# A wavelet front end moved from matrix products to passes along the free axis

## The edit

A partition now holds 8 rows by 128 columns of one image, two images to a group: the 64 blocks of an image fill 64 partitions. All three Haar levels, rows and columns, forward and back, are additions and subtractions along the free axis on GpSimd and VectorE; the last column merge is folded into the attention weights and `own_features`. Four transfers from SBUF to SBUF per image, in pieces of 512 bytes, put the merged image into token order, and two more gather the core's own rows. The maps are used as differences of two outputs against the first, so that a level has two products in place of three for its softmax. The mean is removed by the weights (`fold`), the variance comes from `bn_stats`, and ScalarE takes over the issue of the input transfers. `Y`, `Z`, `ROWS`, `MAP` and `MEAN` disappear from TensorE's list, `xt_hi` and `xt_lo` have two buffers, and all job lists have a new order. The host lays out images and maps by block, per core.

```diff
-TOK_GROUPS = ((0, 2), (2, 3), (5, 3), (8, 2), (10, 3), (13, 3))
+GROUPS = IMAGES // 2
+BLOCK = 8
+LEVEL_SIZES = {1: (4, 64), 2: (2, 32), 3: (1, 16)}
+X_RING = 8
+XT_RING = 2
+HEAD_ROWS = 6
...
-        def haar(eng, name, n):
-            lo1, lo2, step_done, ready = haar_lows[name]
...
+        def split_columns(eng, src, half):
+            pairs = src.rearrange("p r (c two) -> p two r c", two=2)
+            eng.tensor_tensor(half[:, 0], pairs[:, 0], pairs[:, 1], ALU.add)
+            return eng.tensor_tensor(half[:, 1], pairs[:, 0], pairs[:, 1], ALU.subtract)
+        def split_rows(eng, half, dst):
+            pairs = half.rearrange("p s (r two) c -> p s two r c", two=2)
+            eng.tensor_tensor(dst[:, :, 0], pairs[:, :, 0], pairs[:, :, 1], ALU.add)
+            return eng.tensor_tensor(dst[:, :, 1], pairs[:, :, 0], pairs[:, :, 1], ALU.subtract)
+        def merge_rows(eng, src, dst):
+            pairs = dst.rearrange("p s (r two) c -> p s two r c", two=2)
+            eng.tensor_tensor(pairs[:, :, 0], src[:, :, 0], src[:, :, 1], ALU.add)
+            return eng.tensor_tensor(pairs[:, :, 1], src[:, :, 0], src[:, :, 1], ALU.subtract)
+        def merge_columns(eng, half, dst):
+            pairs = dst.rearrange("p r (c two) -> p two r c", two=2)
+            eng.tensor_tensor(pairs[:, 0], half[:, 0], half[:, 1], ALU.add)
+            return eng.tensor_tensor(pairs[:, 1], half[:, 0], half[:, 1], ALU.subtract)
...
-            def gather_own(n):
-                g = back_group(n)
-                first = (n - BACK_GROUPS[g][0]) * OWN
...
+            def turn_image(n):
+                g, part = n // 2, n % 2
+                if part == 0:
+                    image_merged(sp, g)
+                if n >= X_RING:
+                    full(sp, "TX", n - X_RING)
+                for i in range(TILES):
+                    for c in range(CHUNKS):
+                        first = (part * CHUNKS + c) * BLOCKS + i * (P // BLOCK)
+                        sp.dma_start(xr[:, n % X_RING, i, c * P:(c + 1) * P],
+                                     xin[first:first + P // BLOCK, g].rearrange("p (r c) -> p r c", c=P))\
+                            .then_inc(turned[n % X_RING], 16)
+                back = back_group(n)
+                rows = (n - BACK_GROUPS[back][0]) * OWN
+                for c in range(CHUNKS):
+                    first = (part * CHUNKS + c) * BLOCKS
+                    sp.dma_start(own[rows:rows + OWN, back, c * P:(c + 1) * P],
+                                 xin[first:first + BLOCKS:CORES, g].rearrange("p (r c) -> p r c", c=P))\
+                        .then_inc(own_in[back], 16)
...
-            def scale_bands(n):
-                at = n % YH_RING
...
-            def keep_std(n):
-                at = n % XS_RING
-                pool.wait_ge(rstd_ready, n + 1)
...
+            def split_columns_1(g):
+                pool.wait_ge(x_loaded[g], 16)
+                if g == 1:
+                    pool.wait_ge(part_split, 1)
+                else:
+                    pool.wait_ge(rows_split, g - 1)
+                pool_next(pool, split_columns(pool, xin[:, g].rearrange("p (r c) -> p r c", r=BLOCK), half_1))
+            def split_rows_1(g):
+                if g >= 2:
+                    image_merged(pool, g - 2)
+                split_rows(pool, half_1, level(g, 1)).then_inc(rows_split, 1)
+            def split_level_2(g):
+                pool.wait_ge(rows_split, g)
+                if g > 1:
+                    pool.wait_ge(level2_split, g - 1)
+                pool_next(pool, split_columns(pool, low_band(g, 1), half_2))
+                split_rows(pool, half_2, level(g, 2)).then_inc(level2_split, 1)
+            def merge_level_2(g):
+                pool.wait_ge(last_merged, g + 1)
+                pool_next(pool, merge_rows(pool, level(g, 2), back_half_2))
+                pool_next(pool, merge_columns(pool, back_half_2, low_band(g, 1)))
+            def merge_rows_1(g):
+                pool.wait_ge(scaled, g + 1)
+                merge_rows(pool, level(g, 1), features(g)).then_inc(merged, 1)
+            def reciprocal_std(group):
+                first, count = STD_GROUPS[group]
+                at = slice(first % STAT_RING, first % STAT_RING + count)
+                pool.wait_ge(stat_ready, first + count)
+                if first >= STAT_RING:
+                    pool.wait_ge(x_ready, first + count - STAT_RING)
+                pool.tensor_tensor(var[:, at], stat[:, at, :, 2], stat[:, at, :, 5], ALU.add)
+                pool_next(pool, pool.tensor_tensor(high_sq[:, at], stat[:, at, :, 4], stat[:, at, :, 4], ALU.mult))
+                pool_next(pool, pool.tensor_scalar(var[:, at], var[:, at], 2.0 / D, EPS * RECON ** 2, ALU.mult, ALU.add))
+                pool_next(pool, pool.tensor_tensor(var[:, at], var[:, at], high_sq[:, at], ALU.add))
+                pool.tensor_tensor(rstd[:, at], var[:, at], neg_half[:, at], ALU.pow).then_inc(rstd_ready, 1)
...
-            def take_y(n):
-                full(act, "Y", n)
...
-            def variances(n):
-                full(act, "Z", n)
...
+            def scale_fine(g):
+                act.wait_ge(tok_done, g + 1)
+                size = LEVEL_SIZES[1][0] * LEVEL_SIZES[1][1]
+                for b in range(3):
+                    band = bands[:, g % 2, (b + 1) * size:(b + 2) * size]
+                    last = act.activation(band, band, ACT.Copy, scale=weight[:, g % 2, 9 + b:10 + b])
+                last.then_inc(scaled, 1)
...
-            def image_dots(n, half):
-                at = n % YH_RING
...
-            def tok_sums(g):
-                first, count = TOK_GROUPS[g]
...
+            def image_dot(g, col, coeffs, weights, scale):
+                before = dots_after["all"]
+                if before >= 2:
+                    dve.wait_ge(dots_done, before - 1)
+                dots_after["all"] = dots_after[g] = before + 1
+                dve.tensor_tensor_reduce(dot_junk[:, before % 2, 0:coeffs.shape[1]], coeffs, weights, scale, 0.0, ALU.mult, ALU.add,
+                                         dots[:, g % 2, col:col + 1]).then_inc(dots_done, 1)
+            def level1_dot(g, j):
+                if g == 0:
+                    dve.wait_ge(part_split, 1)
+                else:
+                    dve.wait_ge(rows_split, g)
+                dve.wait_ge(map_ready, j + 1)
+                image_dot(g, 6 + j, bands_of(g, 1, 1), map_1[:, j + 1], 0.5)
+            def split_last(g):
+                if g == 0:
+                    dve.wait_ge(part_split, 1)
+                    dve_next(dve, split_columns(dve, low_band(g, 1), head_half_2))
+                    dve_next(dve, split_rows(dve, head_half_2, level(g, 2)))
+                else:
+                    dve.wait_ge(level2_split, g)
+                dve_next(dve, split_columns(dve, low_band(g, 2), half_3))
+                dve_next(dve, split_rows(dve, half_3, level(g, 3)))
+            def scale_coarse(g):
+                dve.wait_ge(tok_done, g + 1)
+                for number, first, of, factor in ((3, 0, slice(2, 6), 1.0 / 16), (2, 1, slice(6, 9), 1.0 / 4)):
+                    size = LEVEL_SIZES[number][0] * LEVEL_SIZES[number][1]
+                    some = bands_of(g, number, first).rearrange("p (b c) -> p b c", c=size)
+                    last = dve.scalar_tensor_tensor(
+                        out=some, in0=some, scalar=factor, in1=weight[:, g % 2, of].unsqueeze(2)
+                        .to_broadcast([P, of.stop - of.start, size]), op0=ALU.mult, op1=ALU.mult)
+                dve_next(dve, last)
+            def statistics(n):
+                turned_in(dve, n)
+                if n >= STAT_RING:
+                    dve.wait_ge(rstd_ready, std_group(n - STAT_RING) + 1)
+                for i in range(TILES):
+                    last = dve.bn_stats(stat[:, n % STAT_RING, i, :], xr[:, n % X_RING, i, :]
+                                        .rearrange("p (k s c) -> p k c s", k=CHUNKS, s=2))
+                last.then_inc(stat_ready, 1)
...
-            def job_y(n):
-                on_dve = sum(image < n for image in HAAR_ON_DVE)
...
-            def job_z(n):
-                at = n % YH_RING
...
-            def job_rows(_):
-                pe.wait_ge(map_in, 16)
...
-            def job_mean(g):
-                first, count = TOK_GROUPS[g]
...
+                pe.wait_ge(dots_done, dots_after[g])
+                pe.matmul(bank("SUM", g)[:, 0:DOT_COLS], image_ones, dots[:, g % 2, :], start=True, stop=True)\
...
```

More of the change, by code:

```diff
@@ L181, in build @@
[L181 to L190, removed]
@@ new lines, in level, with bands_of, low_band @@
+        def level(g, number):
+            first, (rows, cols) = LEVEL_AT[number], LEVEL_SIZES[number]
+            return bands[:, g % 2, first:first + 4 * rows * cols]\
+                .rearrange("p (s t r c) -> p s t r c", s=2, t=2, r=rows)
+        def bands_of(g, number, bands_from):
```

(329 more changed lines are left out.)

1265 lines of the change are left out of this document (423 added, 842 removed), and 36 rows, old and new, of the table PE_PROGRAM.

## What the kernel has to compute

```python
for _ in range(3):                       # _dwt2: Haar split of columns, then of rows
    cur, h, v, d = _dwt2(cur)
    details.append((h, v, d))
aw = sigmoid(cur.reshape(B, -1) @ Wa + ba)
rec = cur * aw[:, :, None]
for (h, v, d), (Wd, bd) in zip(reversed(details), det_params):
    w = softmax(stack([h, v, d], axis=1).reshape(B, -1) @ Wd + bd, axis=-1)
    rec = _idwt2(rec, h * w[:, 0, None, None], v * w[:, 1, None, None], d * w[:, 2, None, None])
h = rec
h = h + attention(layernorm(h), Wq, Wk, Wv, Wo)      # 16 heads of 16, causal
x = layernorm(h)
for xt in x:                                         # over the 16 images, batch 256
    c = sigmoid(xt @ wf.T + c @ uf.T + bf) * c + sigmoid(xt @ wi.T + c @ ui.T + bi) * tanh(xt @ wc.T + c @ uc.T + bc)
return h + tanh(x @ wo.T + c @ uo.T + bo)
```

## The kernel as it stood

| | |
|---|---|
| time, median of 3 runs | 222.81 us (222.46 to 224.29) |
| span of the profiled execution, slowest core | 221.0 us |
| TensorE matmul busy | 197.7 us (89%), 2890 instructions |
| VectorE busy | 167.0 us (76%), 864 instructions |
| ScalarE busy | 149.8 us (68%), 484 instructions |
| GpSimd busy | 117.1 us (53%), 267 instructions |
| DMA | 10.72 MB, 9.18 MB of it read from HBM |
| chain that ended last | TensorE 58%, GpSimd 21%, ScalarE 7%, DMA 5% |

### Its profile

The page is one execution under the profiler, slowest core; times in us unless marked ns, Lnnn a source line. Parts: engine busy times, 40 slices in busy tenths (PEclk is TensorE's granted clock), DMA queues, the critical chain, the costliest instruction groups (busy, mean ns, idle before and its releaser), DMA issues.

```text
span 221.0 us, 7861 instructions; the slowest of 8 cores (219.0 to 221.0 us)
## 1 busy us (share of the span) xinstructions
PE 197.7 (89%) x2890; PEld 163.3 (74%) x2890; DVE 167.0 (76%) x864; ACT 149.8 (68%) x484; POOL 117.1 (53%) x267
## 2 busy tenths in 40 slices
PE   8396696798987999999999899999999999999870
PEld 8193554565774786886979688898978989899760
DVE  1389997899896899899997688775458659774354
ACT  2132265779969899998877887998977999311112
POOL 0192990629999897963668741478407330110003
PEclk9979799999997999999999999999999999999998
DMA  7999950000000000000000000000000000000002
GB/s 176 302 321 342 343 181 0 3 10 0 3 6 7 3 6 10 16 0 0 7 7 9 0 7 12 10 0 9 9 3 4 13 3 3 6 0 3 3 4 95
DMA packets 3957, 10.72 MB, mean 49 GB/s; under 512 B 848, under 2 KB 1872, under 8 KB 3664
## 3 DMA queue, kind: packets, MB, share of 16 engines
q1 hardware_dynamic: 3776, 9.97, 14.1%
q10 hardware_dynamic: 144, 0.26, 0.3%
HBM read 9.18 MB, written 0.52 MB: 44 GB/s over the span
## 4 chain that ended last, share of the span: by engine, by line
PE 58%; POOL 21%; ACT 7%; DMA 5%; issue 4%; DVE 3%; SPq 0%; POOLq 0%; DVEq 0%
PE stage L1510 24%; POOL y L362 6%; POOL haar_lo L360 5%; PE scores L1692 5%; PE stage L1589 4%; PE stage L1704 4%; PE scores L1667 4%; DMA map_raw<-maps_in_d 4%; POOL yh L410 3%; POOL rstd L423 2%; PE stage L1597 2%; PE stage L1722 2%; PE stage L1526 2%; PE small L1510 2%; PE small L1624 2%
## 5 line engine op out<-in xcount | busy, mean ns | idle before, releaser
L1028 DVE CUSTOM_DVE_ANT_1 dot_junk<-yh,wmap 128x128 f32<-128x128 f32 (+1 forms) x144 | 44.4, 366 | 0.6 <-issue 0.4
L410 POOL TENSOR_SCALAR yh<-yh,band_s 128x64 f32<-128x64 f32 (+2 forms) x48 | 32.1, 684 | 0.0
L1158 DVE CUSTOM_DVE_ANT_0 scores<-scores,const 128x128 f32<-128x128 f32 x64 | 21.2, 382 | 9.2 <-PE scores L1692 9.2
L660 ACT ACTIVATE probs<-scores,neg_max 128x128 f32<-128x128 f32 x64 | 26.9, 442 | 1.6 <-DVE neg_max L1158 1.5
L668 ACT ACTIVATE probs<-probs,row_inv_sum 128x128 f32<-128x128 f32 (+1 forms) x60 | 24.4, 476 | 0.0
L421 POOL TENSOR_SCALAR var<-var 128x2 f32<-128x2 f32 x16 | 4.3, 269 | 34.6 <-ACT square_junk L642 34.4
L1510 PE MATMUL stage<-xt_hi,wh_hi 128*128 128x256 f32 x64 | 21.3, 333 | 1.1 <-DVE xt_lo L1177 0.8
L1510 PE MATMUL stage<-wh_hi,xt_hi 128*128 128x256 f32 x64 | 19.8, 309 | 0.5 <-ACT v L629 0.5
L1526 PE MATMUL stage<-y,const 128*128 128x512 f32 x32 | 17.9, 643 | 1.5 <-DVE y L362 1.2
L633 ACT COPY probs_t<-stage 128x384 f32<-128x384 f32 x32 | 15.4, 493 | 4.8 <-PE stage L1704 4.8
L1510 PE MATMUL stage<-xt_hi,wh_lo 128*128 128x256 f32 x64 | 18.2, 284 | 0.0
(11 more groups left out here) (175 smaller groups left out, 684.5 us busy)
## 6 DMA issues: line engine op xcount, KB each, us to landing
xin<-x_in_d SPq DMA_DIRECT2D x7, 512.0 KB, 19.1
w_rest<-rest_in_d SPq DMA_DIRECT2D x1, 1280.0 KB, 18.1
w_ffn<-ffn_in_d SPq DMA_DIRECT2D x1, 1024.0 KB, 22.6
map_raw<-maps_in_d SPq DMA_DIRECT2D x1, 768.0 KB, 9.1
qkv_raw<-qkv_in_d SPq DMA_DIRECT2D x1, 768.0 KB, 14.5
own<-xs SPq DMA_DIRECT2D x32, 16.1 KB, 1.8
xin<-x_in_d SPq DMA_DIRECT2D x2, 256.0 KB, 7.0
const<-second_in_d SPq DMA_DIRECT2D x1, 448.0 KB, 10.7
```

Of the source, the lines that this page charges most:

```text
L410: last = pool.tensor_scalar(yh[:, at, :, first:end], yh[:, at, :, first:end], band_s[:, n, b:b + 1], None, ALU.mult)
L660: act.activation(probs[:, n % 2, m, first:end], scores[:, m, first:end], ACT.Exp, scale=-1.0, bias=neg_max[:, j:j + 1], accum_out=row_sum[ ...
L1028: dve.tensor_tensor_reduce(junk, yh[:, at, :, first:end], weights, 1.0, 0.0, ALU.mult, ALU.add, level_dots[:, n, 0:1] if col == 9 else dot ...
L1158: last = dve.tensor_tensor_reduce(at, at, causal[:, first:end], 1.0, HIGHEST, ALU.add, ALU.min, neg_max[:, 2 * m + part:2 * m + part + 1])
```

## Timing with the edit

The edit cost 17.3% of the run time.

The changed kernel takes 261.89 us (261.32 to 262.54) against 222.63 us: 1.173 times the time, interval 1.167 to 1.179, so it is slower by 39 us where 20 us less were forecast. Times are medians over all runs; ratios leave out the few slow runs, in which the cores of one die, at a lower granted clock, took some per cent longer.

A forecast was written before the change was run, and what follows sets the result against it. The prediction took TensorE to set the end from 33.5 us on, after waiting for data. It summed 222.8 - 19.8 - 4 (row products) + 2 (new waits) + 2 (later first transposition) = 203 us, range 194 to 216.

The forecast's parts named there:

- 24 us of row products: Lines 1526 and 1589 on TensorE: nearly all of 19.8 us between 60 and 200 us back, about half of 8.1 before.
- about as much work as now: VectorE between 60 and 200 us: 144 products become 56, statistics and small passes are added; now 110.6 of 140 us.
- 2 us for new waits: Charge added to the time because VectorE would be nearly as full as TensorE.
- some 12 us of GpSimd passes per pair: GpSimd, per image pair: six 512-element and eight 128-element passes, some 12 us against roughly 18 us of TensorE work.
- the slope that it names: GpSimd pass times used for the estimate: 0.64 us for 256 elements, 0.44 us for 128.
- The strongest way to the other side: Turned images late throughout, TensorE starves, 24 us return as gaps, first transposition at 42 us: 227 us; slower by over 1%: 0.08.
- The head: Start-up chain from load to statistics and scaling: first transposition at 36 to 37 us, 2 us later than before.

## Afterwards

### Why the prediction was wrong

The main cause: the change loads VectorE and GpSimd, which also block each other, so that the wavelet stage, and no longer TensorE, sets the pace. With that load made small (map products over 16 elements, GpSimd's 512-element passes cut to 64, the transfers into token order not tied to the merge) and every job list kept, the kernel took 223.73 us in place of 261.89, 38 of the 39 us lost. That explains the loss against the kernel before. The further 20 us, down to the 203 forecast, stay open.

- The prediction took 24 us of row products off TensorE and off the time. That TensorE would be relieved was right: 27.9 us of them behind 33.5 us are gone. The step from there to the time was wrong: TensorE's relief counts only while it is the engine that sets the end. Between 60 and 200 us it was busy 136.9 us before and is busy 111.1 now.
- The step that failed: the prediction counted "about as much work as now" for VectorE and charged 2 us for new waits. Behind its first K product TensorE is without work for 46.3 us, where it was 13.0: 33 us more, in place of 2. The count of work was not the fault, the price was, as if each engine ran alone. VectorE's busy time rose from 167.0 to 187.5 us. (Between 60 and 200 us it is 107.9 against 110.6, but fewer pairs pass in that time.) The five small products of a pair need 0.34 to 0.36 us (192 elements), 0.20 (48) and 0.17 (16) when GpSimd is idle or works on a few elements, but on average they took 806, 723 and 492 ns: 16 x 0.46 + 16 x 0.52 + 8 x 0.32 = 18 us more, most of the rise of 20.5. They wait out GpSimd's passes over 512 elements of 1.05 to 1.39 us. VectorE's 32-element splits are stretched in the same way, to 607, 358, 554 and 357 ns on average, where merges of that size take 184 to 193; with GpSimd's long passes cut they took 277 to 323. With one-input sums in place of the products the averages were 345, 198 and 160 ns, and the kernel took 252.19 us. The kernel before held the warning: its 128-element product took 0.28 us in most cases and 0.69 us once, when it met a 256-element pass of GpSimd.
- The estimate of some 12 us of GpSimd passes per pair was about right: the six of 512 elements come to 7.5 us and the eight of 128 to 4.2, though the slope that it names gives 9.7 us for the fourteen. The conclusion drawn from it, that 12 us beside 18 us of TensorE work cost nothing, was wrong. Each pass stands in the chain split, products, softmax, scaling, merge, transfer into token order, and also blocks VectorE. With the 512-element passes cut to 64 elements alone the kernel took 243.18 us, a gain of 20 us by the ratios to the kernel before, the largest of a single part.
- The strongest way to the other side was named (late turned images, each engine in its fixed order), with 227 us, and all ways to a slower kernel together were given 0.08. It was the right mechanism and too small. By its own terms it comes to 230 us: 222.8 with the 24 us back as gaps, and 7.5 us for a first transposition at 42 us. Pairs are merged about 22 us apart (45, 65, 89, 110, 127, 153 and 177 us). VectorE waits 12.1 us for turned images and GpSimd 18.4 us for the statistics. Nor had the issue of the transfers a price: the twelve of a pair leave SyncE one after another, about 0.6 us each, so that the pair whose merge ended at 112.5 us is in place at 121.0. With these transfers freed from the merge alone the kernel took 255.77 us; with one-input sums as well, 244.28.
- The head was put at a first transposition of 36 to 37 us. It came at 40.3 us, against 34.5 before, and the first K product 7.7 us later than before. The first eight pieces of the turned images, issued while the bulk loads ran, took 3.3 to 6.9 us to land, where the median of all is 2.4 us; the one of 6.9 us stands in the chain that ended last. Even with the load of VectorE and GpSimd made small the first K product came at 43.9 us.
- The clock was not in the sum. Behind a gap TensorE works at half of its clock, 1.2 in place of 2.4 GHz, as these windows of the changed kernel show (columns: stretch, its length, TensorE busy, granted clock, DMA share, GB/s):

```profile
90.00:95.00 5.00, 0.65 (x3) 0.88 0.30 46
95.00:100.00 5.00, 5.00 (x24) 0.50 0.42 69
130.00:135.00 5.00, 0.16 (x8) 0.63 0.36 61
135.00:140.00 5.00, 5.00 (x88) 0.50 0.38 64
```

It explains why TensorE's busy time behind the first K product is 169.0 us where 171.3 - 26.9 = 144.4 would be left at the old clock. The slow clock follows from the gaps; what it adds to them is not settled. With 192 dummy products in the gaps the clock there rose from 0.84 to 0.95 and the real products took 18 us less, yet the kernel took 260.01 us. But 24 us of the dummy products stood in the chain that ended last, so that run does not price the clock alone.

The Trainium skill, "SBUF — State Buffer", section "SBUF: two separate sides", has the two engines' shared port pair as an exclusive lock and not as a division of bandwidth. The lengths above agree: a 16-element product took either 0.17 us or, beside a 512-element pass, 1.03 us. That the lock lasts for the whole of any GpSimd instruction is not what the trace shows, and there the measurement decides: beside the reciprocal root on four numbers per partition, which takes 1.10 us, the 48-element products took 0.20 us.

Open: why the kernel with the small load stands at 223.73 us and not nearer the predicted 203. Its first K product is 7.2 us later than in the kernel before, TensorE is without work 8.8 us longer behind it, and the clock there is 0.93 for 0.99; whether other job orders would win this back was not tried. How the 38 us divide between GpSimd's length, the blocking and the coupling is only bounded, as the parts overlap: 20 us with the passes cut, 10 with one-input sums, 7 with the transfers freed, each alone.

### What to carry to other kernels

Before work is moved off a full engine, draw the chain that will feed it, and price each step with the other engines at work, not by its mean when alone. VectorE operations with two SBUF inputs and long GpSimd passes cannot be counted as parallel: one short product behind a long pass costs the rest of the pass, so look for the spread of a group's durations (here 0.28 to 0.69 us for one size) before its mean is scaled. If the fed engine shows a slow clock, fill the gaps once, and see whether the filling stands in the chain that ended last: only if it does not, a time that stays the same says that the cause lies upstream.

### What the runs showed of the hardware

- The blocking depends on what GpSimd does, not on its being busy. Beside the reciprocal root on four numbers per partition, which takes 1.10 us (from 107.00 us), the 48-element products at 107.44 and 107.57 us still took 0.20 us each; beside a 512-element addition of 1.04 us, 1.07 us.
- A plain sum of the same bands (one SBUF input) is not blocked: five sums in 0.92 us beside passes of 1.27 and 1.29 us. But one SBUF input does not always keep an instruction free: in the changed kernel a copy of four elements per partition took 1.22 us beside a pass of GpSimd and ended with it (50.70 and 50.68 us).

```profile
49.48 1.22 DVE L1134 COPY gate_b<-const 128x4 f32<-128x4 f32 x1
...
49.24 1.44 POOL L304 TENSOR_TENSOR bands<-half 128x512 f32<-128x512 f32 x1
```

- GpSimd passes of one size differ with the layout: 1.14 and 1.05 us on average for the column split of 512 elements, 1.38 and 1.39 for the row split. Part of this is the blocking: with one-input sums and the freed transfers the same passes took 1.04 and 1.04, and 1.27 and 1.27 us.
- Filling 10 gaps with dummy products raised the mean granted clock of the eight cores from between 0.81 and 0.87 to between 0.91 and 0.94, and the kernel took 260.01 us for 261.89.
